# Joining the two difference maps with four full-row matmuls, spread over the step, in place of eight quarter-width ones in one place

### What is the reference?

```python
att1 = jnp.where(causal, einsum('bqhd,bkhd->bhqk', q1, k1) * scale, -inf)
att2 = jnp.where(causal, einsum('bqhd,bkhd->bhqk', q2, k2) * scale, -inf)
a1, a2 = softmax(att1), softmax(att2)
att = a1 - lam_full[None, :, None, None] * a2
y = jnp.einsum('bhqk,bkhd->bqhd', att, v)     # 16 heads, 32 value columns each
y = (y - mean(y)) / sqrt(var(y) + LN_EPS)     # and then the projection @ Wc
```

### What was edited?

The differential attention joins its maps per block of 512 queries, over all 128 partitions, in place of per pair of maps, over 64 partitions with the four blocks side by side in the four column groups. A step has four `C` entries (one 128 x 64 by 512-column matmul, one copy of 64 partitions, one DMA of 64 rows each) in place of two (four 64 x 32 by 512 matmuls, one copy of 128 partitions, one DMA each); they stand 8 slots apart (two tiles of keys) from the slot where both stood. `yo` still has two buffers, now taken in turn by the four blocks. The banks of `psA` are numbered from the step's parity in place of a running count; a step now takes 151 of them in place of 149, so that the turn is broken once in two steps. With one map nothing but the numbering of the first pieces differs.

```diff
         if two_maps:
-            for pair in range(2):
-                put(HV * C_AT, "C", pair)
+            for Q in range(QB):
+                put(HV * (C_AT + 2 * Q), "C", Q)
...
-        def ring_slots(order, before):
+        def ring_slots(order, s):
-            used = [(k, a) for k, a in order if k in RING_KINDS]
-            return {u: ((before + n) % NRING, n) for n, u in enumerate(used)}
+            used = lambda o: [(k, a) for k, a in o if k in RING_KINDS]
+            like = step_order(two, True, True) if len(used(order)) == NR1 else order
+            banks = {u: (n + s * NR) % NRING for n, u in enumerate(used(like))}
+            return {u: (banks[u], n) for n, u in enumerate(used(order))}
...
-                def result_out(st, s):
+                def result_out(st, s, Q):
                     if two:
-                        for pair in range(2):
-                            sp.wait_ge(s_yn, st * 2 + pair + 1)
-                            sp.dma_start(yT[ds(st * YR + pair * VW, VW), :].rearrange("d (q c) -> q d c", c=BLK),
-                                         yo[:, pair, :]).then_inc(s_yo[pair], 16)
-                    else:
+                        sp.wait_ge(s_yn, st * QB + Q + 1)
+                        sp.dma_start(yT[ds(st * YR, YR), Q * BLK:(Q + 1) * BLK], yo[0:YR, Q % 2, :]).then_inc(s_yo[Q % 2], 16)
+                    elif Q == 0:
...
-                def difference(pair, st, s, slot):
+                def difference(Q, st, s, slot):
                     pe.wait_ge(s_z, st)
-                    own = slice(pair * 2 * VW, (pair + 1) * 2 * VW)
-                    for Q in range(QB):
-                        last = nc.tensor.matmul(psA[Q * VW:(Q + 1) * VW, slot, 0:BLK],
-                                                C["merge"][own, pair * VW:(pair + 1) * VW],
-                                                rec[own, 1 - s, Q * BLK:(Q + 1) * BLK], start=True, stop=True)
-                    last.then_inc(s_af, 1)
+                    nc.tensor.matmul(psA[0:YR, slot, 0:BLK], C["merge"], rec[:, 1 - s, Q * BLK:(Q + 1) * BLK],
+                                     start=True, stop=True).then_inc(s_af, 1)
...
-                    for pair in range(2):
-                        difference(pair, steps, steps % 2, (TOTAL + pair) % NRING)
+                    for Q in range(QB):
+                        pe.wait_ge(s_ar, steps * NA)
+                        pe.wait_ge(s_mT, steps * NK)
+                        pe.wait_ge(s_yn, (steps - 1) * QB + max(Q - NRING + 1, 0))
+                        difference(Q, steps, steps % 2, (Q + NRL + NR) % NRING)
...
-                def difference(pair, st, slot, count):
+                def difference(Q, st, slot, count):
                     dve.wait_ge(s_af, count)
-                    if st > 1:
-                        dve.wait_ge(s_yo[pair], (st - 1) * 16)
-                    v.tensor_copy(yo[:, pair, :], psA[:, slot, 0:BLK]).then_inc(s_yn, 1)
+                    if not (isinstance(st, int) and (st - 1) * (QB // 2) + Q // 2 == 0):
+                        dve.wait_ge(s_yo[Q % 2], ((st - 1) * (QB // 2) + Q // 2) * 16)
+                    v.tensor_copy(yo[0:YR, Q % 2, :], psA[0:YR, slot, 0:BLK]).then_inc(s_yn, 1)
```

More of the change, by code:

```diff
@@ L1417, in attention_phase @@
         NK = len(KINDS)
-        TOTAL = NR0 + NR1 + (steps - 2) * NR + NRL
         CH = (4, 4, 4)
@@ L1436, in steps_of, with first_slots @@
                 body(st, st % 2, st // 2, True, False, st * NR + before)
-        def ring_slots(order, before):
-            used = [(k, a) for k, a in order if k in RING_KINDS]
-            return {u: ((before + n) % NRING, n) for n, u in enumerate(used)}
+        def ring_slots(order, s):
[3 more added lines that the diff above has]
+            return {u: (banks[u], n) for n, u in enumerate(used(order))}
+        def first_slots():
+            used = [(k, a) for k, a in FIRST_MAXIMA if k in RING_KINDS]
+            return {u: ((n - NR0) % NRING, n) for n, u in enumerate(used)}
         def released(order, slots, earlier, earlier_slots, st):
@@ L1461, in released @@
                     else:
-                        last[bank] = (s_yn, (at - 1) * 2 + a + 1)
+                        last[bank] = (s_yn, (at - 1) * QB + a + 1)
             return out
@@ L1517, in body @@
                     if prev:
-                        result_out(st - 1, 1 - s)
+                        for Q in range(QB):
+                            result_out(st - 1, 1 - s, Q)
                 load_values(0, 0)
@@ L1525, in _ @@
                 inverses_in(end, s, end // 2)
-                result_out(end, s)
+                for Q in range(QB):
+                    result_out(end, s, Q)
                 for u in range(2):
-                    sp.wait_ge(s_yo[u], 16 * (steps if two else steps // 2))
+                    sp.wait_ge(s_yo[u], 16 * (steps * QB // 2 if two else steps // 2))
             @block.gpsimd
@@ L1644, in _ @@
                                 pe.wait_ge(s_ar, p + 1 if p <= KIND_LAST[0] else p)
-                        slot = n % NRING
+                        slot = (n - NR0) % NRING
                         n += 1
@@ L1653, in body @@
                     order = step_order(two, prev, nxt)
-                    slots = ring_slots(order, before)
-                    earlier = FIRST_MAXIMA if not prev else step_order(two, st > 1, True)
-                    freed = released(order, slots, earlier, ring_slots(earlier, before - uses(earlier)), st)
+                    slots = ring_slots(order, s)
+                    earlier = step_order(two, True, True) if prev else FIRST_MAXIMA
+                    freed = released(order, slots, earlier, ring_slots(earlier, 1 - s) if prev else first_slots(), st)
                     pe.wait_ge(s_v[s], 16 * (use + 1))
@@ L1683, in _ @@
                 if two:
-                    pe.wait_ge(s_ar, steps * NA)
-                    pe.wait_ge(s_mT, steps * NK)
-                    pe.wait_ge(s_yn, (steps - 1) * 2)
-                    for pair in range(2):
-                        difference(pair, steps, steps % 2, (TOTAL + pair) % NRING)
+                    for Q in range(QB):
+                        pe.wait_ge(s_ar, steps * NA)
+                        pe.wait_ge(s_mT, steps * NK)
+                        pe.wait_ge(s_yn, (steps - 1) * QB + max(Q - NRING + 1, 0))
+                        difference(Q, steps, steps % 2, (Q + NRL + NR) % NRING)
             @block.scalar
@@ L1798, in _ @@
                 if two:
-                    for pair in range(2):
-                        difference(pair, steps, (TOTAL + pair) % NRING, TOTAL + pair + 1)
+                    last = NR0 + NR1 + (steps - 2) * NR + NRL
+                    for Q in range(QB):
+                        difference(Q, steps, (Q + NRL + NR) % NRING, last + Q + 1)
 def output_phase(nc, name, D, C, x, stats, yT, wo, scale, norm):
```

### What does the profiler show before the change?

One profiled execution on the slowest core, in us unless ns is written; L12 is line 12 of the kernel. 1 busy time (PEld: TensorE's weight loads), 2 busy tenths in 40 slices (PEclk: granted clock), 3 DMA queues, 4 the chain that ended last, 5 costly groups with the idle time before them and its releaser, 6 DMA issues. The chain is left out here.

```text
span 5883.0 us, 82790 instructions
## 1 busy us (share of the span) xinstructions
PE 4998.4 (85%) x29216; PEld 2698.7 (46%) x29216; DVE 3366.2 (57%) x6313; ACT 2561.0 (44%) x5102; POOL 1826.0 (31%) x1800
## 2 busy tenths in 40 slices
PE   6566479999988566489996999999999999799896
PEld 3455333333325355347992333333333333255886
DVE  7511468887755822241117788888888888343111
ACT  2311217766662311132224176766767767512221
POOL 2388311111111188624331022322322222104332
PEclk9778789999999687799998899999999999899998
DMA  3477561223213177614995421221221221120897
GB/s 107 116 149 149 135 177 32 64 51 73 65 30 128 47 168 151 144 53 167 329 300 169 146 46 42 50 61 42 60 54 40 65 49 39 55 69 1 290 310 257
DMA packets 502633, 659.30 MB, mean 112 GB/s; under 512 B 146414, under 2 KB 357422, under 8 KB 497102
## 3 DMA queue, kind: packets, MB, share of 16 engines
q1 hardware_dynamic: 369262, 500.98, 27.1%
q0 software_dynamic: 133056, 154.15, 13.4%
HBM read 489.33 MB, written 164.20 MB: 111 GB/s over the span
## 5 line engine op out<-in xcount | busy, mean ns | idle before, releaser
L1724 DVE TENSOR_REDUCE ea_mx<-ea_psA 128x1 f32<-128x512 f32 (+3 forms) x2304 | 1370.4, 654 | 231.4 <-PE ea_psA L1579 144.2
L1706 ACT ACTIVATE ea_pr<-ea_psB 128x512 f32<-128x512 f32 (+3 forms) x2560 | 1192.5, 536 | 529.7 <-PE ea_psB L1602 520.2
L1579 PE MATMUL ea_psA<-ex_kx,ex_qx 99*128 99x512 bf16 (+3 forms) x2560 | 868.0, 357 | 18.8 <-DVE ea_mx L1724 13.1
L1602 PE MATMUL ea_psB<-ex_qx,ex_kx 99*128 99x512 bf16 (+3 forms) x2560 | 846.3, 349 | 0.2
L1724 DVE TENSOR_REDUCE ba_mx<-ba_psA 128x1 f32<-128x512 f32 (+3 forms) x1152 | 687.1, 654 | 150.4 <-PE ba_psA L1579 101.7
L1706 ACT ACTIVATE ba_pr<-ba_psB 128x512 f32<-128x512 f32 (+3 forms) x1280 | 601.7, 536 | 295.2 <-PE ba_psB L1605 155.3
L1619 PE MATMUL ea_psO<-ea_pr,ea_vx 128*32 128x512 f32 (+3 forms) x5120 | 604.8, 544 | 25.0 <-POOL ea_pr L1548 16.9
L1579 PEld LDWEIGHTS ea_psA<-ex_kx,ex_qx 99*128 99x128 bf16 x2560 | 250.3, 98 | 555.4 <-DVE ea_mx L1724 421.8
L1579 PE MATMUL ba_psA<-bx_kx,bx_qx 108*128 108x512 bf16 (+3 forms) x1280 | 442.4, 362 | 9.2 <-PEq L1146 4.5
L1602 PE MATMUL ba_psB<-bx_qx,bx_kx 108*128 108x512 bf16 (+3 forms) x1280 | 426.1, 350 | 19.5 <-DMA bx_qx<-ba_mT 19.1
L1602 PEld LDWEIGHTS ea_psB<-ex_qx,ex_kx 99*128 99x128 bf16 x2560 | 246.9, 98 | 277.0 <-ACT ea_pr L1706 104.0
(11 more groups left out here) (528 smaller groups left out, 8161.4 us busy)
## 6 DMA issues: line engine op xcount, KB each, us to landing
de_wg<-in_L_rg SPq DMA_DIRECT2D x64, 512.0 KB, 4.9
de_wu<-in_L_ru SPq DMA_DIRECT2D x64, 512.0 KB, 6.0
de_wd<-in_L_rd SPq DMA_DIRECT2D x64, 512.0 KB, 7.3
fe_wg<-in_L_rg SPq DMA_DIRECT2D x64, 512.0 KB, 4.7
fe_wu<-in_L_ru SPq DMA_DIRECT2D x64, 512.0 KB, 5.9
fe_wd<-in_L_rd SPq DMA_DIRECT2D x64, 512.0 KB, 7.4
ae_w<-in_L_w SPq DMA_DIRECT2D x64, 384.0 KB, 3.7
ce_w<-in_L_w SPq DMA_DIRECT2D x64, 384.0 KB, 3.8
```

Source lines behind the costliest of these rows:

```text
L1579: last = nc.tensor.matmul(psA[:, slot, at:at + n], qx[0:KB, s, hh, t * P:(t + 1) * P], kx[0:KB, s, hh, k:k + n], start=True, stop=not diag)
L1602: last = nc.tensor.matmul(psB[:, slot, off:BLK], kx[0:KB, s, hh, kt * P:(kt + 1) * P], qx[0:KB, s, hh, Q * BLK + off:(Q + 1) * BLK], start ...
L1706: nc.scalar.activation(pr[:, j % 4, hh, off:BLK], psB[:, exp_slot(n), off:BLK], ACT.Exp).then_inc(s_exp, 1)
L1724: v.tensor_reduce(out, src, AX.X, ALU.max).then_inc(s_ar, 1)
```

### What were the times without the change?

| | |
|---|---|
| median of 3 runs | 5891.68 us (5884.78 to 5902.22) |
| the profiled execution: its own time / span in the profile | 5884.78 us / 5883.0 us |
| busy over the span: TensorE, VectorE, ScalarE, GpSimd | 85%, 57%, 44%, 31% |
| busy in the 1000 us from 3750 to 4750 us, inside the differential attention: TensorE, VectorE, ScalarE, GpSimd | 976.5, 847.1, 708.3, 271.4 us |
| granted TensorE clock in the same stretch | 0.99 of full speed |
| difference matmuls (L1630) | 128, each as two instructions, first at 3545.1 us, last at 5094.9 us |
| copies of their results to `yo` (L1760) | 32, median 686 ns |

### What did the forecast say?

The prediction took TensorE to bound the differential attention, VectorE close behind. It summed 25 us over 15 steps and 4 us behind the last step to 29 us, and forecast 5920 us, 8 times in 10 between 5901 and 5938.

### Did it help?

Run time went up by 0.65%.

The kernel after takes 5926.06 us (median of 11 runs, 5908.64 to 5944.18), against 5884.78 us for the kernel before in the same comparison (11 runs, 5867.15 to 5912.47). The ratio is 1.0065, with a 95% interval of 1.0048 to 1.0083: slower by 38 us, with 28 to 49 us as the bounds (the ratio is not that of the two medians, which are 41 us apart). The profiled execution took 5916.1 us in its span, 33.1 us more than before.

What follows compares the result with a forecast made beforehand.

Steps and rivals of the forecast that it cites:

- The addition per step: Differential attention, each step: 1.7 us stays, between VectorE's 1.3 and TensorE's 2.6; 15 steps give 25 us.
- the term behind the last step: Differences after the last step: four serial ones take about 7 us against 1.96 us; with copies overlapping, 4 us more.
- Main cause: TensorE in the differential attention: a step's four new matmuls cannot share the array, 3.60 us in place of 1.03 us.
- The step in which part of the addition is absorbed: Each step: part of TensorE's 2.57 us falls into times it would have waited for VectorE anyway, leaving 1.7 us.
- The price of a matmul: TensorE, each new difference: 0.90 us per float32 matmul of 512 columns, two instructions of 0.45 us; four take 3.60 us.
- The price of the copies: VectorE, each step: two more copies of about 0.65 us each add 1.29 us; half of the partitions saves nothing.
- Spreading: Four differences apart within each step: gives back the small waits around the old pair, 0.39 us on VectorE.
- The broken turn of the banks: Bank numbering across steps: costs well under 1 us in every second step, left in the range.
- The rival: Old burst in each step: spreading gives back more than its 2.6 us cost, time near 5870 us; faster had chance 0.05.

### Why was the prediction right, and which terms of its sum were not?

**Outcome.** A slowdown of 28 us to 5920 us was forecast, in a range of 5901 to 5938 us; measured were 5926.06 us, 38 us over before by the ratio 1.0065 (interval 28 to 49 us). Direction, main reason and time held. That 5920 us came within 6 us is in part luck. The addition per step was too low (25 us in the sum, 46 us in the trace), the term behind the last step had the wrong sign (4 us more forecast, 1.8 us less measured), and the two errors partly cancelled. And the sum started from 5891.68 us, a median of 3 runs; from the 5884.78 us of the comparison it would have ended near 5914 us.

**Main cause, forecast and shown.** TensorE limits the differential attention. Before, a step's eight difference matmuls of 64 x 32 lay in eight different parts of the array (two row groups by four column groups) and streamed their 512 float32 columns side by side, in 1.03 us for all of them. The four matmuls of 128 x 64 all hold the same rows and columns of the array, and streamed one after another, at 1.00 us each when apart. So there are four turns in place of one, and the step grew by 3.3 us, 46 us over 14 steps. Streaming half of the columns took 0.42 to 0.43 us off each of the four places and brought the step from 108.5 to 106.75 us. In the kernel before, moving one of the two pairs 8 slots away, with every matmul and copy as it was, added one turn and 1.09 us. In the kernel after, replacing each full-row matmul by two small ones side by side left the step at 108.4 us. The Trainium skill (TensorE: Matmul & The Clock Gate, Part 3: Packing small matmuls — row/col tiling) says that matmuls at different tile positions run concurrently and that a pack lasts about as long as one of them plus some 4 ns for each further tile. The trace agrees that they run side by side: the first eight instructions of the old differences start within 0.05 us (3650.48 to 3650.53 us in the trace), each 0.007 us behind the last in place of 0.004.

That the new ones hold all 128 rows is not what makes them take turns. The products with the values hold all rows as well, in four column groups, and in the kernel before four of them, of 128 x 32 and two instructions each, take 0.99 us together (3649.00 us to the next matmul at 3650.00 us):

```profile
3649.00 1.06 PE L1619 MATMUL ea_psO<-ea_pr,ea_vx 128*32 128x512 f32 x8 [0.15 <-ACT ea_pr L1706]
3650.00 0.28 PE L1602 MATMUL ea_psB<-ex_qx,ex_kx 99*128 99x256 bf16 x1
```

The new differences all write partitions 0 to 63, so they share their columns too. No run put two of them into the two halves of the columns, so what that would take is not shown.

**The step in which part of the addition is absorbed: failed.** The forecast priced the addition at 2.57 us per step and then kept 1.7 us, since TensorE was seen to wait for VectorE. Next to nothing was absorbed. Those waits (231.1 us in 1000 before, 232.9 us after) stand where they stood, and of the 40 tiles of keys that a step works through, those without a new matmul kept their duration to 0.02 us, but for tile 30, which gave back 0.08 us (tile 22, whose wait changes from step to step, shows nothing either way). They are waits of the weight loads. TensorE's matmuls were busy for 976.5 of the same 1000 us before, so most of this waiting overlaps matmuls that still stream and is no slack of TensorE.

**The price of a matmul: a little low.** 0.90 us came from a long row of float32 matmuls. Four back to back did hold TensorE for 3.58 us, close to the 3.60 us forecast. One alone among bfloat16 matmuls held it for 1.00 us and started 0.15 us behind a short matmul whose like is followed after 0.06 us elsewhere: 1.09 us together. In one of the three new places the growth was 1.19 us: there the matmul started 0.23 us behind the short one ahead of it, why is open. Per step this makes 3.3 us in place of 2.57.

**The price of the copies: right in size, without effect.** Two more copies of 0.68 us per step were forecast to add 1.3 us to VectorE and to set the lower bound of what stays. They are there, and half of the partitions did save nothing (0.68 us against 0.69), but cutting each copy to 0.42 us left the step at 108.46 us. VectorE was no second limit at that place, and its price no lower bound.

**Spreading: neither gain nor loss in sum.** With all four at the old place the step was 108.59 us against 108.45 us, the lowest of each. The small waits that spreading was to give back were not worth anything. What it does avoid is a wait of the third copy for the store of its buffer, 1.76 us on VectorE and about 0.9 us on TensorE, and it pays about as much for breaking in three times more.

**Behind the last step: wrong sign.** 4 us more were forecast, and 1.8 us less were measured. The matmuls and copies did end later, by 4.2 us (7.43 us in place of 3.28 us). What was missed is the other end: between the last copy's end and the next phase lay 8.7 us before and 2.8 us after. An old store walked over four blocks by 32 rows, and the packets of the last two were in flight from 5098.76 to 5106.00 us; the new ones, of 64 rows, land in 2.3 us (median). With each old store cut into four of 32 rows and nothing else changed, the stretch from the last matmuls to the next phase fell from 11.95 to 8.10 us (one run). The Trainium skill (DMA: Bandwidth & Descriptors, Why a DMA increments its semaphore by 16 and not by 1) says that the number of engines a transfer uses is the largest one up to 16 that divides the outermost dimension of both of its patterns. By that rule, the old pattern, with 4 outermost, would run on 4 engines and the new ones on 16. The trace agrees: an old store has 4 packets of 4 bytes beside its data and at most 5 data packets were in flight at once for the two, a new store has 16 and up to 16.

**The broken turn of the banks: no cost.** It was left at under 1 us in every second step. The traces show none: the tiles at the start of a step are equal in the two kernels to 0.01 us, in odd and in even steps.

**The rival.** That the burst of two banks and two copies held up both engines by more than 2.6 us per step had a chance of 5% with "faster". The tile of keys it stands in took 3.08 us with the burst and 3.06 us with a single new matmul, so the burst held up TensorE by its own 1.03 us and no more than a single one does.

### What carries over to other kernels?

Count float32 matmuls by turns of the array and not by number: small ones in different row and column groups, issued together, cost one turn; merged into larger ones that share their rows and columns, or set apart from one another, they cost one turn each. Where TensorE sets the pace, price an added matmul in full, and somewhat above its price in a long row of its kind; a wait of the weight loads is no slack to hide it in. At a phase's open end look at the shape of the last store as well: here one with an outermost dimension of 4 took longer to land than all of the matmuls and copies ahead of it.

### What did the runs show of the hardware that was not expected?

Inside a steady part of the program the engines repeat their schedule to 0.01 us: tiles 25, 27 and 29 took 3.79, 4.03 and 3.78 us both with full and with halved copies, in the traces of two kernels. A change of a fraction of a microsecond per step can be read there, while whole runs of one kernel differ by 40 us. A float32 matmul among bfloat16 ones costs 1.00 us of its own and 0.09 us ahead of it, against 0.86 us for each next one in a row of them (in the kernel with all four together, 3.58 us is 1.00 plus three times 0.86). The Trainium skill (FP8 and Floating Point Precision, TensorE Precision Notes) says that true FP32 is 4 passes through the array. The 0.86 us agree with a spacing of about 0.22 us between bfloat16 matmuls of 512 columns here, four times which is 0.88 us.
